# A fused four-layer graph network on one core: integers loaded first, input layer norm on ScalarE, first type sums ahead of the keys' product, first root product in three fp32r passes, one residual sum

## The chip, the cores and the metric

One core of a Trainium2 chip. The metric is the device time of one execution in microseconds; several runs of the same kernel are taken and their median is given. Times inside the execution are counted from the first instruction of the profiled one.

## The reference

Four pre-normalised graph layers with residuals over 128 nodes of 512 features and 2048 edges (`src`, `dst`, a type 0 to 7 and two weights for each edge). All are fp32.

```
h = max(layernorm(x), 0);  x = x + attention(h)     # k, q = h Wk, h Wq (256 wide), v = h Wv; edge biases from a gate
h = max(layernorm(x), 0);  x = x + rgcn2(h)
h = max(layernorm(x), 0);  x = x + relu(A_w (h U * s) Vt + bias)
h = max(layernorm(x), 0);  x = x + relu(N (h W^T + b))

rgcn(h) = segment_sum(coef[type] . (h basis)[src] * edge_weight, dst) + bias + h loop_w     # four bases, eight types
rgcn2(h) = rgcn(relu(rgcn(h)))                      # second layer with its own weights, without relu
```

The part `h loop_w` is called the root product here.

## The kernel before

Nodes lie on the 128 partitions, so every activation is one 128x512 tile. The sparse work is turned into products: for each chunk of 128 edges (16 chunks, `EC`) VectorE compares an iota with per-edge keys and writes rows of zeros and ones. `pair_rows(c)` (L461) writes `pair_oh`, 128x512; `type_rows(c)` (L466) writes `type_oh`, 128x256, which `weighted(c)` on ScalarE (L309) multiplies with the high and the low part of the edge weight into `type_n`; for chunks 8 to 15 `weighted_rows(c)` on VectorE (L472) does both at once. TensorE sums chunks in PSUM: `type_sums(c)` (four products, L698) into `ps_t0` and `ps_t1`, `gate_sums(c)` (L712) into `ps_g`.

An fp32 product takes four passes at TensorE. Where the kernel saves time it splits an operand in a rounded high half of type fp32r, written by ScalarE (`high0`, `high1`, L315), and the rest, written by VectorE in the place of the operand itself (`low0`, `low1`, L478), and adds three fp32r products: high by high, high by low, low by high. A weight of 512x512 is split in two halves (k, 0) and (k, 1) of 128x1024. In the first R-GCN layer the four bases `w0[1]` to `w0[4]` are split so; its root weight `w0[0]` is used whole, in fp32, by `loop0` (L793), whose left operand `h1_t` is the turned `h1`. The second layer's root product `loop1` (L801 to L803) is split.

Each engine has a program of its own, written out by hand; instructions of one engine run in that order, and counting semaphores tie the engines together. SyncE issues nearly all loads in one queue (L223 to L245): `x`, the edge integers, the small values, the four chunks of `wkq`, then the other weights.

The order at the start. VectorE computes mean and variance of `x` (`input_norm`, L494, L495), writes the centred and clipped `cen0` in two halves (L499), then the keys (L504 to L510), the split of the edge weights (L514, L515), rows for the first chunks, and the gate (from L529). ScalarE computes the standard deviation (L327), copies the turned `cen0` into `h_t` (L330), loads the table of Exp (L331), then `weighted(0)`, the gate's Exp (L334), `weighted(1)`, and takes the product of the keys and queries out of PSUM with the scale (`kq`, L338). TensorE runs 20 warm-up products with zeros (`keep_warm`, L676), turns `cen0` (L685), runs 3 more, then the keys' and queries' product (L724), `type_sums(0)`, the turn of `kq` (L729), `type_sums(1)`, `type_sums(2)`, `gate_sums`.

The order around the first root product. VectorE adds the attention output to `x1` (L577), takes its statistics, writes the weighted rows of chunks 11 to 15, the low half of `h1` (L593), `norm_row` (L597), `low0(1,0)`, `low0(1,1)`, the copy of `ps_t1` (L601), `low0(2,0)`, six `adj_lo` (L606), `low0(2,1)`. TensorE turns `h1` (L685), ends the type sums, and then:

```python
loop0((0, 1))
pe.wait_ge(S["mix_w_ready"], 2)
pe.wait_ge(S["h1_t_ready"], 2)
for i in range(2):
    pe.wait_ge(S[("t0_taken", "t1_taken")[i]], 1)
    mix(0, mix_banks[i], [(n, i) for n in range(3)]).then_inc(S["mix_done"], 1)
    last = mix(i, mix_banks[2], [(3, i)])
last.then_inc(S["mix_done"], 1)
loop0((2, 3)).then_inc(S["loop0_used"], 1)
```

Behind it come `aggregate` (L826 to L831), `first_bases` (L839 to L844) and `basis` (L851 to L853) of the first layer, and the same for the second. After the second layer VectorE adds `x1` in two 256-wide halves, each with an accumulated row sum (L651), forms the mean (L641), centres the lower half (L643) for TensorE's next turn, while ScalarE centres the upper half and sums the squares (L434, L435).

Of the kernel before, what the change touches and what calls it, by code (L numbers as in the profile page):

```python
# [44 lines left out]

NORM, W1, EK, EQ, IDXB, IDXM, S2, COMP, SMALLS = 0, 16, 32, 36, 40, 41, 42, 43, 51


def gnn_stack(nc: bass.Bass, x_d, ints_d, smalls_d, biases_d, rows_d, wkq_d, wv_d, conv_d, u_d, vt_d, w3_d, out_d):
    with ExitStack() as ctx:  # L50
# [34 lines left out]
        def tile(name, slot, dt=F32):  # L85
# [13 lines left out]
        w0_lo = [None] + [tile(f"w0_lo{k}", 2 + k, F32R) for k in range(1, BASES + 1)]  # L99
        w0_hi = [None] + [tile(f"w0_hi{k}", 7 + k, F32R) for k in range(1, BASES + 1)]  # L100
# [7 lines left out]
        h1_t = at("h1_t", [P, DC, P], F32, GATE_ROWS)  # L108
# [10 lines left out]
        ints = sb("ints", [P, 3, EC], I32)  # L119
        parts = sb("parts", [P, 2, EC], I32)  # L120
        keys = sb("keys", [P, 5, EC])
        smalls = sb("smalls", [P, SMALLS])
# [66 lines left out]
        names = """ld_ints ld_smalls ld_x ld_wv ld_split ld_u ld_vt ld_rows ld_bias3 stored  # L189
            iota_ready ident_ready eq_ready mix_w_ready gate_w_ready warm_ready eps_ready  # L190
            var0 std0 rstd0 cen0_ready cen0_turned h_t_ready norm_ready gate_z gate_e dstm_rows gate_hi_rows gate_lo_rows
# [3 lines left out]
            h1_ready h1_hi h1_lo h1_turned h1_t_ready mix_done adj_hi adj_lo norm_cols_ready  adj_t_ready  # L195
# [5 lines left out]
            table_ready chain_v chain_g""".split()  # L201
        S = {n: sem(n) for n in names}
        ld_wkq = [sem(f"ld_wkq{c}") for c in range(DC)]
# [48 lines left out]
        def _(pool):  # L252
# [18 lines left out]
            pool.wait_ge(S["ld_smalls"], 16)  # L271
# [29 lines left out]
        def _(act):  # L301
            def weighted(c):
                act.wait_ge(S["type_rows"], c + 1)
                if c == 0:
# [42 lines left out]
            act.activation(rows_hi[:], rows[:], ACT.Copy, scale=low_row[:]).then_inc(S["rows_masked"], 1)  # L347
            weighted(4)
# [103 lines left out]
        def _(dve):  # L452
# [16 lines left out]
            def weighted_rows(c):  # L469
                dve.wait_ge(S["t_used"], c - NORM_RING + 1)  # L470
# [9 lines left out]
            def low0(k, i):  # L480
                low_half(w0[k], w0_hi[k], w0_lo[k], S["w0_hi"], S["w0_lo"], k - 1, i)
# [10 lines left out]
            def input_norm():  # L492
                dve.wait_ge(S["ld_x"], 16)
                link(dve.bn_stats(stats[:, 0:6], x0[:]))  # L494
                dve.bn_aggr(stats[:, 6:8], stats[:, 0:6]).then_inc(S["var0"], 1)  # L495
                dve.wait_ge(S["var0"], 1)
                for i in range(2):
                    h = slice(i * HALF, (i + 1) * HALF)
                    dve.tensor_scalar(cen0[:, h], x0[:, h], stats[:, 6:7], 0.0, ALU.subtract, ALU.max).then_inc(S["cen0_ready"], 1)  # L499
# [6 lines left out]
            dve.scalar_tensor_tensor(keys[:, 0, :], rel, float(DSTL), parts[:, 0, :], ALU.mult, ALU.add)  # L506
            link(dve.scalar_tensor_tensor(keys[:, 1, :], parts[:, 0, :], -1.0, dst, ALU.mult, ALU.add))
            dve.scalar_tensor_tensor(keys[:, 3, :], keys[:, 1, :], float(P // DSTM), src, ALU.mult, ALU.add)
            dve.tensor_copy(keys[:, 4, :], parts[:, 0, :])
            link(dve.scalar_tensor_tensor(keys[:, 2, :], parts[:, 1, :], float(P // DSTL - 1), keys[:, 0, :], ALU.mult, ALU.add))  # L510
            dve.wait_ge(S["iota_ready"], 1)
            split = norm_hl[:, 0, :].bitcast(F32R)
            dve.wait_ge(S["ld_smalls"], 16)
            link(dve.tensor_copy(split, smalls[:, NORM:NORM + EC]))  # L514
            dve.tensor_tensor(norm_hl[:, 1, :], smalls[:, NORM:NORM + EC], norm_hl[:, 0, :], ALU.subtract).then_inc(S["norm_ready"], 1)  # L515
# [7 lines left out]
            dve.reciprocal(rstd[:, 0:1], std[:, 0:1]).then_inc(S["rstd0"], 1)  # L523
            low5 = iota[:, 0:DSTM].rearrange("p (o m) -> p o m", o=1).broadcast_to([P, EC, DSTM])
# [48 lines left out]
            weighted_rows(10)  # L573
            for i in range(2):
# [13 lines left out]
            for c in range(11, EC):  # L588
                weighted_rows(c)
            for i in range(2):  # L590
# [22 lines left out]
            low0(3, 0)  # L613
            low0(3, 1)
# [22 lines left out]
            def center(n, x):  # L637
# [3 lines left out]
                dve.tensor_scalar(neg_mean[:, n:n + 1], tot[:, n, 0:1], tot[:, n, 1:2], -1.0 / D, ALU.add, ALU.mult).then_inc(S[mean], 1)  # L641
# [7 lines left out]
            for i in range(2):  # L649
                h = slice(i * HALF, (i + 1) * HALF)  # L650
                dve.scalar_tensor_tensor(x2[:, h], ps_a[:, h], 1.0, x1[:, h], ALU.mult, ALU.add,  # L651
                                         accum_out=tot[:, 0, i:i + 1]).then_inc(S["x2_ready"], 1)
# [20 lines left out]
        def _(pe):  # L673
# [46 lines left out]
            keep_warm(3, ps_o)  # L720
# [5 lines left out]
            type_sums(0)  # L726
# [4 lines left out]
            type_sums(1)  # L731
# [57 lines left out]
            def loop0(chunks):  # L789
                pe.wait_ge(ld_conv[0], 16)  # L790
                for c in chunks:
                    pe.wait_ge(S["h1_t_ready"], c // 2 + 1)
                    last = pe.matmul(conv_acc[0][:], h1_t[:, c, :], w0[0][:, c, :], start=False, stop=False)  # L793
                return last

            def loop1():
                for c in range(DC):
                    pe.wait_ge(S["w1_lo"], 2 * BASES + c // 2 + 1)
                    pe.wait_ge(S["h2t_lo"], c // 2 + 1)
                    acc = conv_acc[1][:]  # L800
                    pe.matmul(acc, h2t_hl[:, 0, c, :], w1_hi[BASES][:, c, :], start=False, stop=False)  # L801
                    pe.matmul(acc, h2t_hl[:, 0, c, :], w1_lo[BASES][:, c, :], start=False, stop=False)
                    last = pe.matmul(acc, h2t_hl[:, 1, c, :], w1_hi[BASES][:, c, :], start=False, stop=(c == DC - 1))  # L803
                return last
# [158 lines left out]
```

## Time and profile before

| | us |
|---|---|
| median of 3 runs | 92.08 (91.84 to 92.08) |
| the profiled execution | 91.69 |
| its span, first to last instruction | 89.9 |
| TensorE busy with products | 85.5 |
| VectorE busy | 61.8 |
| ScalarE busy | 49.4 |
| GpSimd busy | 8.4 |

Between the profiled execution's time and its span lie 1.8 us outside of the instructions. Busy times overlap and are not to be added. A product's row holds its way through the array too, so rows of products lie over each other; the chain of waits gives each of them the time by which it moves the end.

### The profile page before, as it was taken

To read this page: it belongs to the slowest core of one execution; us is meant where nothing else is said; L and a number is where in the kernel's file an instruction comes from. 1 tells how busy PE (TensorE), PEld (TensorE's weight loads), DVE (VectorE), ACT (ScalarE), POOL (GpSimd) and SP (SyncE) were. 2 spreads that over 40 slices of the span, in tenths; PEclk is the share of its full clock that TensorE was granted. 3 is DMA by queue.
4 is the path that set the end of the run, shared out by engine and by line. 5 is a ranking of instruction groups with operands and counts; after the bars stand their busy time and mean duration, and the time that the engine had idled before them with its cause. 6 is when DMAs were issued, how large, how long until landed. Compare 5 with 4: busy or idle time off the path is not lost.

```text
span 89.9 us, 1185 instructions
## 1 busy us (share of the span) xinstructions
PE 85.5 (95%) x391; PEld 62.7 (70%) x391; DVE 61.8 (69%) x152; ACT 49.4 (55%) x99; POOL 8.4 (9%) x29
## 2 busy tenths in 40 slices
PE   5999999999999999999999999999999999999970
PEld 3754778774468888595888887688888875767830
DVE  0499999929678899939499998379997017154040
ACT  6069880389988799527599470299800006306200
POOL 6478400000000000000000000420000000000000
PEclk9999999999999999999999999999999999999998
DMA  2699999999999930000480089980000000000003
GB/s 35 194 351 268 378 398 388 389 382 384 365 227 363 385 141 0 0 0 0 130 344 0 15 313 369 363 339 1 0 0 0 7 0 0 0 0 0 0 0 117
DMA packets 8468, 14.94 MB, mean 166 GB/s; under 512 B 1164, under 2 KB 1420, under 8 KB 8463
## 3 DMA queue, kind: packets, MB, share of 16 engines
q1 hardware_dynamic: 8461, 14.87, 47.9%
q8 instruction: 3, 0.05, 0.2%
q14 instruction: 2, 0.02, 0.0%
q10 hardware_dynamic: 2, 0.00, 0.0%
HBM read 14.61 MB, written 0.26 MB: 165 GB/s over the span
## 4 chain that ended last, share of the span: by engine, by line
PE 93%; DVE 2%; issue 1%; ACT 0%; DVEq 0%
PE ps_t L698 17%; PE ps_o L676 5%; PE ps_g L712 4%; PE ps_a L724 4%; PE ps_b L754 4%; PE ps_o L793 4%; PE ps_s L909 2%; PE ps_s L676 2%; PE ps_o L852 2%; PE ps_o L851 2%; PE ps_o L853 2%; PE ps_a L839 2%; PE ps_a L840 2%; PE ps_a L853 2%; PE ps_a L852 2%; PE ps_o L844 2%
## 5 line engine op out<-in xcount | busy, mean ns | idle before, releaser
L478 DVE TENSOR_TENSOR w_lo<-w,w_hi 128x1024 fp32r<-128x1024 f32 x18 | 20.8, 1218 | 0.0
L315 ACT CAST w_hi<-w 128x1024 fp32r<-128x1024 f32 x18 | 17.9, 1064 | 0.0
L698 PE MATMUL ps_t<-pair_oh,type_n 128*128 128x512 f32 x64 | 16.6, 403 | 0.0
L698 PEld LDWEIGHTS ps_t<-pair_oh,type_n 128*128 128x128 f32 x64 | 11.7, 188 | 3.0 <-issue 0.5
L309 ACT ACTIVATE type_n<-type_oh,norm_hl 128x256 fp32r<-128x256 f32 x16 | 7.1, 497 | 4.0 <-DVE type_oh L466 3.9
L461 DVE TENSOR_SCALAR pair_oh<-iota,keys 128x512 fp32r<-128x512 f32 x16 | 6.7, 482 | 0.0
L434 ACT ACTIVATE r<-r,neg_mean 128x256 f32<-128x256 f32 x1 | 0.5, 508 | 10.1 <-DVE neg_mean L641 10.1
L298 POOL TENSOR_TENSOR r<-h_hl 128x256 f32<-128x256 f32 x2 | 1.4, 738 | 47.4 <-DVE h_hl L623 47.4
L472 DVE TENSOR_SCALAR type_n<-iota,keys,norm_hl 128x256 fp32r<-128x256 f32 x16 | 5.5, 405 | 0.0
L676 PE MATMUL ps_o<-zeros 128*128 128x256 bf16 x23 | 4.3, 363 | 1.1 <-DVE zeros L489 1.1
L676 PEld LDWEIGHTS ps_o<-zeros 128*128 128x128 bf16 x23 | 2.9, 131 | 2.0 <-DVE zeros L489 1.1
L651 DVE SCALAR_TENSOR_TENSOR r<-ps_a,x 128x256 f32<-128x256 f32 x2 | 0.8, 423 | 4.9 <-PE ps_a L803 4.9
L712 PE MATMUL ps_g<-pair_oh,gate_oh 128*96 128x512 f32 x16 | 4.1, 399 | 0.0
L793 PE MATMUL ps_o<-w,h_t 128*128 128x512 f32 x8 | 3.8, 592 | 0.0
L724 PE MATMUL ps_a<-wkq,r 128*128 128x512 f32 x8 | 3.7, 601 | 0.0
L754 PE MATMUL ps_b<-wv,r 128*128 128x512 f32 x8 | 3.6, 596 | 0.0
L851 PE MATMUL ps_o<-w_hi,g_hl 128*128 128x512 f32 x8 | 3.3, 414 | 0.0
L839 PE MATMUL ps_a<-w_hi,g_hl 128*128 128x512 f32 x8 | 3.2, 402 | 0.0
L712 PEld LDWEIGHTS ps_g<-pair_oh,gate_oh 128*96 128x96 f32 x16 | 2.5, 162 | 1.0
L852 PE MATMUL ps_o<-w_lo,g_hl 128*128 128x512 f32 x8 | 3.1, 394 | 0.0
L840 PE MATMUL ps_a<-w_lo,g_hl 128*128 128x512 f32 x8 | 3.1, 390 | 0.0
L853 PE MATMUL ps_o<-w_hi,g_hl 128*128 128x512 f32 x8 | 3.1, 390 | 0.0
(278 smaller groups left out, 176.3 us busy)
## 6 DMA issues: line engine op xcount, KB each, us to landing
w<-in_conv SPq DMA_DIRECT2D x10, 1024.0 KB, 11.1
wkq<-in_wkq SPq DMA_DIRECT2D x4, 256.0 KB, 3.9
wv<-in_wv SPq DMA_DIRECT2D x1, 1024.0 KB, 7.4
w<-in_w SPq DMA_DIRECT2D x1, 1024.0 KB, 7.7
r<-in_x SPq DMA_DIRECT2D x1, 256.0 KB, 2.6
bias<-in_biases SPq DMA_DIRECT2D x1, 256.0 KB, 9.5
out<-h SPq DMA_DIRECT2D x2, 128.0 KB, 1.7
rows<-in_rows SPq DMA_DIRECT2D x1, 132.0 KB
```

The costliest lines, as they stand in the source:

```text
L309: act.activation(type_n[:, c % NORM_RING, j, :], type_oh[:, c % ONES_RING, :], ACT.Copy, scale=norm_hl[:, j, c:c + 1]).then_inc(S["type_n_ ...
L315: act.copy(flat(w_hi[:, c, :]), flat(w[:, c, :])).then_inc(done, 1)
L461: dve.tensor_scalar(pair_oh[:, c, :], iota[:], keys[:, 3, c:c + 1], None, ALU.is_equal).then_inc(S["pair_rows"], 1)
L478: dve.tensor_tensor(flat(w_lo[:, c, :]), flat(w[:, c, :]), flat(w_hi[:, c, :]).bitcast(F32), ALU.subtract).then_inc(done, 1)
L676: pe.matmul(bank[:, 0:HALF], zeros[:, 0:P], zeros[:], start=True, stop=True)
L698: last = pe.matmul(ps_t[i][:], type_n[:, c % NORM_RING, j, i * P:(i + 1) * P], pair_oh[:, c, :], start=(c == 0 and j == 0), stop=(c == EC ...
L712: last = pe.matmul(ps_g[0:GATES * DSTM, :], gate_oh[:, c, :], pair_oh[:, c, :], start=(c == 0), stop=(c == EC - 1))
L724: last = pe.matmul(ps_a[:], h_t[:, c, :], wkq[:, c, :], start=(c == 0), stop=(c == DC - 1))
L754: last = pe.matmul(ps_b[:], h_t[:, c, :], wv[:, c, :], start=(c == 0), stop=(c == DC - 1))
L793: last = pe.matmul(conv_acc[0][:], h1_t[:, c, :], w0[0][:, c, :], start=False, stop=False)
L852: pe.matmul(acc, g_hl[:, 0, c, b, :], w_lo[k][:, c, :], start=False, stop=False)
L853: last = pe.matmul(acc, g_hl[:, 1, c, b, :], w_hi[k][:, c, :], start=False, stop=(stop and c == DC - 1))
```

## The change

- **Loads.** The edge integers and the small values become one transfer, `head`, issued first. `x` is loaded in two halves, the lower by SyncE behind `head`, the upper by ScalarE as its first instruction.
- **Input norm.** ScalarE does it: a pass over `x` with an accumulated sum gives the negative mean; two passes give `cen0`; after the copies of `h_t` a pass of squares with an accumulated sum gives the variance, then the root. VectorE has none of it and begins with the keys.
- **First type sums.** `weighted(0)` leaves ScalarE, `type_rows(0)` leaves VectorE; VectorE writes chunk 0 with `weighted_rows(0)`. TensorE runs `type_sums(0)` straight after the turn of `cen0`, in place of the three warm-up products, and `type_sums(1)` before the turn of `kq`.
- **First root product.** `w0[0]` is split as the bases are, by ScalarE behind `rows_hi` and by VectorE, `low0(0,0)` before `x1` and `low0(0,1)` behind the last weighted rows. The turned `h1` is split too (`h1t_hl`). `loop0` and `loop1` become one function `loop` with three fp32r products for each chunk.
- **Order on VectorE and ScalarE.** The copy of `ps_t1` moves to ScalarE; `low0(1,1)` moves behind the six `adj_lo`; `norm_row` moves behind `low0(3,0)`. A table `LOWS` gives the order in which the low halves come.
- **Residual sum.** The sum after the second R-GCN layer is one 512-wide instruction with one accumulator read; the mean needs one operand less.

```diff
             # SyncE
-            sp.dma_start(x0[:], x_d).then_inc(S["ld_x"], 16)
-            sp.dma_start(ints[:], ints_d).then_inc(S["ld_ints"], 16)
-            sp.dma_start(smalls[:], smalls_d).then_inc(S["ld_smalls"], 16)
+            sp.dma_start(head[:], head_d).then_inc(S["ld_head"], 16)
+            sp.dma_start(x0[:, 0:HALF], x_d[:, 0:HALF]).then_inc(ld_x[0], 16)
             # ScalarE
+            act.dma_start(x0[:, HALF:D], x_d[:, HALF:D]).then_inc(ld_x[1], 16)
             act.wait_ge(S["eps_ready"], 1)
             act.activation(table[:, 0:1], eps[:], ACT.Sqrt).then_inc(S["table_ready"], 1)
             act.dma_start(bias_r[:], biases_d[0:1, :]).then_inc(S["ld_rows"], 16)
-            act.wait_ge(S["var0"], 1)
-            act.activation(std[:, 0:1], stats[:, 7:8], ACT.Sqrt, bias=eps[:]).then_inc(S["std0"], 1)
+            for i in range(2):
+                act.wait_ge(ld_x[i], 16)
+            act.activation(r4[:], x0[:], ACT.Copy, scale=-1.0 / D, accum_out=stats[:, 0:1]).then_inc(S["mean0"], 1)
+            act.wait_ge(S["mean0"], 1)
+            for i in range(2):
+                h = slice(i * HALF, (i + 1) * HALF)
+                act.activation(cen0[:, h], x0[:, h], ACT.Relu, bias=stats[:, 0:1]).then_inc(S["cen0_ready"], 1)
             for i in range(2):
                 act.wait_ge(S["cen0_turned"], i + 1)
                 act.copy(flat(h_t[:, 2 * i:2 * i + 2, :]), h0_banks[i][:, 0:HALF]).then_inc(S["h_t_ready"], 1)
+            act.activation(r4[:], x0[:], ACT.Square, bias=stats[:, 0:1], accum_out=stats[:, 1:2]).then_inc(S["ssq0"], 1)
+            act.wait_ge(S["ssq0"], 1)
+            act.activation(std[:, 0:1], stats[:, 1:2], ACT.Sqrt, bias=eps[:], scale=1.0 / D).then_inc(S["std0"], 1)
             act.activation(table[:, 1:2], eps[:], ACT.Exp).then_inc(S["table_ready"], 1)
-            weighted(0)
...
             act.activation(rows_hi[:], rows[:], ACT.Copy, scale=low_row[:]).then_inc(S["rows_masked"], 1)
+            high0(0, 0)
+            high0(0, 1)
...
-                act.copy(flat(h1_t[:, 2 * i:2 * i + 2, :]), turn_banks[0][i][:, 0:HALF]).then_inc(S["h1_t_ready"], 1)
+                act.copy(flat(h1t_hl[:, 0, 2 * i:2 * i + 2, :]), turn_banks[0][i][:, 0:HALF]).then_inc(S["h1t_hi"], 1)
             high0(4, 1)
             act.wait_ge(S["t_half"], 1)
             act.copy(t_sb[:, 0, :], ps_t0[:]).then_inc(S["t0_taken"], 1)
+            act.wait_ge(S["t_used"], EC)
+            act.copy(t_sb[:, 1, :], ps_t1[:]).then_inc(S["t1_taken"], 1)
             # VectorE
-            input_norm()
-            dve.wait_ge(S["ld_ints"], 16)
+            dve.wait_ge(S["ld_head"], 16)
...
-            type_rows(0)
             pair_rows(0)
+            weighted_rows(0)
...
             weighted_rows(10)
+            low0(0, 0)
...
             for c in range(11, EC):
                 weighted_rows(c)
+            low0(0, 1)
+            for i in range(2):
+                dve.wait_ge(S["h1t_hi"], i + 1)
+                dve.tensor_tensor(flat(h1t_hl[:, 1, 2 * i:2 * i + 2, :]), turn_banks[0][i][:, 0:HALF],
+                                  flat(h1t_hl[:, 0, 2 * i:2 * i + 2, :]).bitcast(F32), ALU.subtract).then_inc(S["h1t_lo"], 1)
...
             low0(1, 0)
-            low0(1, 1)
-            dve.wait_ge(S["t_used"], EC)
-            dve.tensor_copy(t_sb[:, 1, :], ps_t1[:]).then_inc(S["t1_taken"], 1)
             low0(2, 0)
...
+            low0(1, 1)
             low0(2, 1)
...
-            for i in range(2):
-                h = slice(i * HALF, (i + 1) * HALF)
-                dve.scalar_tensor_tensor(x2[:, h], ps_a[:, h], 1.0, x1[:, h], ALU.mult, ALU.add,
-                                         accum_out=tot[:, 0, i:i + 1]).then_inc(S["x2_ready"], 1)
+            dve.scalar_tensor_tensor(x2[:], ps_a[:], 1.0, x1[:], ALU.mult, ALU.add,
+                                     accum_out=tot[:, 0, 0:1]).then_inc(S["x2_ready"], 2)
             # TensorE
             turn(cen0, h0_banks, "cen0_ready", "cen0_turned")
-            keep_warm(3, ps_o)
+            type_sums(0)
...
             last.then_inc(S["kq_done"], 1)
-            type_sums(0)
+            type_sums(1)
             pe.wait_ge(S["kq_taken"], 1)
...
-                    last = pe.matmul(conv_acc[0][:], h1_t[:, c, :], w0[0][:, c, :], start=False, stop=False)
+                    low_ready(w_ready, k, c)
+                    pe.wait_ge(S[xt_ready], c // 2 + 1)
+                    acc = conv_acc[layer][:]
+                    pe.matmul(acc, xt_hl[:, 0, c, :], w_hi[:, c, :], start=False, stop=False)
+                    pe.matmul(acc, xt_hl[:, 0, c, :], w_lo[:, c, :], start=False, stop=False)
+                    last = pe.matmul(acc, xt_hl[:, 1, c, :], w_hi[:, c, :], start=False, stop=(c == last_c))
```

## Rows read from the trace of the kernel before

**Rows 1.** Profile page, chain that ended last: shares of the span by engine.

```profile
PE 93%; DVE 2%; issue 1%; ACT 0%; DVEq 0%
```

**Rows 2.** Chain of waits in order of time: start us, us, what.

```profile
5.64 0.33 PE ps_o L676 x3
5.97 3.55 PE ps_a L724 x8
...
36.84 1.72 PE ps_o L793 x4
...
71.18 0.23 PE ps_a L801
```

**Rows 3.** Timeline, first ten microseconds: start us, us, instruction, [idle before <-releaser].

```profile
0.75 0.38 SPq L223 DMA_DIRECT2D r<-in_x  x1
...
1.07 0.51 ACTq L325 DMA_DIRECT2D bias_r<-in_biases  x1
1.18 0.42 SPq L224 DMA_DIRECT2D ints<-in_ints  x1
...
3.42 0.69 DVE L494 BATCH_NORM_STATS2 stats<-r 128x6 f32<-128x512 f32 x1 [2.40 <-DMA r<-in_x]
...
5.20 0.20 PEld L685 LDWEIGHTS ps_s<-ident,r 128*128 128x128 f32 x2
...
6.07 1.28 ACT L331 ACT_TABLE_LOAD   x1
...
7.36 0.20 ACT L331 ACTIVATE table<-eps 128x1 f32<-128x1 f32 x1
...
9.26 0.16 DVE L529 TENSOR_SCALAR gate<-gate 128x16 f32<-128x16 f32 x1
```

**Rows 4.** DMA issues by line: KB each, median us from issue to landing.

```profile
wkq<-in_wkq SPq DMA_DIRECT2D x4, 256.0 KB, 3.9
...
r<-in_x SPq DMA_DIRECT2D x1, 256.0 KB, 2.6
...
ints<-in_ints SPq DMA_DIRECT2D x1, 24.0 KB, 2.4
```

**Rows 5.** Timeline of ScalarE behind the second R-GCN layer.

```profile
75.00 0.51 ACT L434 ACTIVATE r<-r,neg_mean 128x256 f32<-128x256 f32 x1 [10.13 <-DVE neg_mean L641]
75.41 0.71 ACT L435 ACTIVATE r<-r,neg_mean 128x512 f32<-128x512 f32 x1
76.02 0.19 ACT L435 ACTIVATION_READ_ACCUMULATOR r<-r,neg_mean 128x1 f32 x1
```

**Rows 6.** Timeline of VectorE behind the second R-GCN layer.

```profile
73.94 0.43 DVE L651 SCALAR_TENSOR_TENSOR r<-ps_a,x 128x256 f32<-128x256 f32 x1 [4.88 <-PE ps_a L803]
...
74.63 0.08 DVE L651 DVE_READ_ACCUMULATOR r<-ps_a,x 128x1 f32 x1
74.75 0.21 DVE L641 TENSOR_SCALAR neg_mean<-tot 128x1 f32<-128x1 f32 x1
```

**Rows 7.** VectorE's groups by line and shape: busy us, mean ns, idle before.

```profile
L478 DVE TENSOR_TENSOR w_lo<-w,w_hi 128x1024 fp32r<-128x1024 f32 x18 | 20.8, 1218 | 0.0
...
L570 DVE SCALAR_TENSOR_TENSOR v_lo<-ps_b,rstd,v_hi 128x512 fp32r<-128x512 f32 x1 | 0.8, 751 | 0.7 <-ACT v_hi L363 0.7
...
L555 DVE TENSOR_SCALAR row_max<-row_max 128x1 f32<-128x1 f32 x1 | 0.2, 155 | 0.0
```

**Rows 8.** Timeline, 17 to 37 us: waits and weight loads around the changed work.

```profile
17.20 0.91 ACT L309 ACTIVATE type_n<-type_oh,norm_hl 128x256 fp32r<-128x256 f32 x2 [3.88 <-DVE type_oh L466]
...
18.63 0.97 PEld L750 LDWEIGHTS ps_s<-gate_w,r 96*128 96x128 f32 x8 [0.28 <-ACT r L350]
...
27.29 0.48 DVE L577 SCALAR_TENSOR_TENSOR x<-ps_s,row_sum,r 128x256 f32<-128x256 f32 x1 [0.88 <-PE ps_s L778]
...
32.35 0.37 PEld L685 LDWEIGHTS ps_x<-ident,h 128*128 128x128 f32 x2
...
36.45 0.41 PEld L793 LDWEIGHTS ps_o<-w,h_t 128*128 128x128 f32 x2
```

More of the change, by code:

```diff
@@ L44, with gnn_stack @@
 ARENA = ROWS + 12288
+LOWS = {"w0_lo": [(0, 0), (0, 1), (1, 0), (2, 0), (1, 1), (2, 1), (3, 0), (3, 1), (4, 0), (4, 1)],
+        "w1_lo": [(k, i) for k in range(BASES + 1) for i in range(2)]}
 NORM, W1, EK, EQ, IDXB, IDXM, S2, COMP, SMALLS = 0, 16, 32, 36, 40, 41, 42, 43, 51
-def gnn_stack(nc: bass.Bass, x_d, ints_d, smalls_d, biases_d, rows_d, wkq_d, wv_d, conv_d, u_d, vt_d, w3_d, out_d):
+INTS = 3 * EC
+def gnn_stack(nc: bass.Bass, x_d, head_d, biases_d, rows_d, wkq_d, wv_d, conv_d, u_d, vt_d, w3_d, out_d):
     with ExitStack() as ctx:
@@ L98, in gnn_stack @@
         w0 = [tile(f"w0_{k}", 2 + k) for k in range(BASES + 1)]
-        w0_lo = [None] + [tile(f"w0_lo{k}", 2 + k, F32R) for k in range(1, BASES + 1)]
-        w0_hi = [None] + [tile(f"w0_hi{k}", 7 + k, F32R) for k in range(1, BASES + 1)]
+        w0_lo = [tile(f"w0_lo{k}", 2 + k, F32R) for k in range(BASES + 1)]
+        w0_hi = [tile(f"w0_hi{k}", 7 + k, F32R) for k in range(BASES + 1)]
         w1 = [tile(f"w1_{k}", k) for k in range(BASES + 1)]
@@ L117, in gnn_stack @@
         rows_hi = at("rows_hi", [SPLIT_ROWS, D], F32R, TILE * 11)
-        ints = sb("ints", [P, 3, EC], I32)
+        head = sb("head", [P, INTS + SMALLS])
+        ints = head[:, 0:INTS].bitcast(I32).rearrange("p (a e) -> p a e", a=3)
+        smalls = head[:, INTS:INTS + SMALLS]
         parts = sb("parts", [P, 2, EC], I32)
         keys = sb("keys", [P, 5, EC])
-        smalls = sb("smalls", [P, SMALLS])
         ident = sb("ident", [P, P])
@@ L194, in gnn_stack @@
             att_max prob_ready mass_ready mass_hi mass_rows p_turned p_t_hi p_t_lo mass_t_ready rows_masked rows_split low_row_ready m_done x1_ready half1 var1 std1 rstd1 nmr_ready
-            h1_ready h1_hi h1_lo h1_turned h1_t_ready mix_done adj_hi adj_lo norm_cols_ready  adj_t_ready
+            h1_ready h1_hi h1_lo h1_turned h1t_hi h1t_lo mix_done adj_hi adj_lo norm_cols_ready  adj_t_ready
             w0_hi w0_lo loop0_used bases0_used agg0_done g0_hi g0_lo conv0_done
@@ L200, in gnn_stack @@
             l2_done x3_ready mean3 cen3_low cen3_high cen3_turned cen3_t_ready ssq3 std3 rstd3 w3_done y_low y_high l3_done x4_ready
-            table_ready chain_v chain_g""".split()
+            table_ready dst_key chain_v chain_g""".split()
         S = {n: sem(n) for n in names}
+        ld_x = [sem(f"ld_x{i}") for i in range(2)]
         ld_wkq = [sem(f"ld_wkq{c}") for c in range(DC)]
@@ L469, in weighted_rows @@
             def weighted_rows(c):
-                dve.wait_ge(S["t_used"], c - NORM_RING + 1)
+                if c >= NORM_RING:
+                    dve.wait_ge(S["t_used"], c - NORM_RING + 1)
                 for j in range(2):
@@ L490, in _ @@
             dve.memset(eps[:], LN_EPS).then_inc(S["eps_ready"], 1)
[L492 to L496, printed above, removed]
-                for i in range(2):
-                    h = slice(i * HALF, (i + 1) * HALF)
-                    dve.tensor_scalar(cen0[:, h], x0[:, h], stats[:, 6:7], 0.0, ALU.subtract, ALU.max).then_inc(S["cen0_ready"], 1)
-            input_norm()
             src, dst, rel = ints[:, 0, :], ints[:, 1, :], ints[:, 2, :]
-            dve.wait_ge(S["ld_ints"], 16)
+            split = norm_hl[:, 0, :].bitcast(F32R)
+            dve.wait_ge(S["ld_head"], 16)
             dve.tensor_scalar(parts[:, 0, :], dst, DSTM - 1, None, ALU.bitwise_and)
@@ L506, in _ @@
             dve.scalar_tensor_tensor(keys[:, 0, :], rel, float(DSTL), parts[:, 0, :], ALU.mult, ALU.add)
+            dve.tensor_copy(split, smalls[:, NORM:NORM + EC])
             link(dve.scalar_tensor_tensor(keys[:, 1, :], parts[:, 0, :], -1.0, dst, ALU.mult, ALU.add))
-            dve.scalar_tensor_tensor(keys[:, 3, :], keys[:, 1, :], float(P // DSTM), src, ALU.mult, ALU.add)
-            dve.tensor_copy(keys[:, 4, :], parts[:, 0, :])
-            link(dve.scalar_tensor_tensor(keys[:, 2, :], parts[:, 1, :], float(P // DSTL - 1), keys[:, 0, :], ALU.mult, ALU.add))
+            dve.scalar_tensor_tensor(keys[:, 2, :], parts[:, 1, :], float(P // DSTL - 1), keys[:, 0, :], ALU.mult, ALU.add)
+            dve.tensor_tensor(norm_hl[:, 1, :], smalls[:, NORM:NORM + EC], norm_hl[:, 0, :], ALU.subtract).then_inc(S["norm_ready"], 1)
+            link(dve.scalar_tensor_tensor(keys[:, 3, :], keys[:, 1, :], float(P // DSTM), src, ALU.mult, ALU.add))
+            dve.tensor_copy(keys[:, 4, :], parts[:, 0, :]).then_inc(S["dst_key"], 1)
             dve.wait_ge(S["iota_ready"], 1)
[L512 to L515, printed above, removed]
-            type_rows(0)
             pair_rows(0)
+            weighted_rows(0)
             dve.tensor_scalar(gate[:, 0, :], smalls[:, W1:W1 + EC], smalls[:, IDXB:IDXB + 1], smalls[:, IDXM:IDXM + 1],
@@ L613, in _ @@
             low0(3, 0)
+            dve.wait_ge(S["deg_std"], 1)
+            dve.reciprocal(deg[:, 2:3], deg[:, 1:2]).then_inc(S["deg_inv"], 1)
+            dve.wait_ge(S["deg_inv"], 1)
+            dve.tensor_scalar(norm_row[:], cnt_i[:], deg[:, 2:3], None, ALU.mult).then_inc(S["norm_row_ready"], 1)
             low0(3, 1)
@@ L640, in center @@
                 dve.wait_ge(S[x_ready], 2)
-                dve.tensor_scalar(neg_mean[:, n:n + 1], tot[:, n, 0:1], tot[:, n, 1:2], -1.0 / D, ALU.add, ALU.mult).then_inc(S[mean], 1)
+                if n == 0:
+                    dve.tensor_scalar(neg_mean[:, 0:1], tot[:, 0, 0:1], -1.0 / D, None, ALU.mult).then_inc(S[mean], 1)
+                else:
+                    dve.tensor_scalar(neg_mean[:, 1:2], tot[:, 1, 0:1], tot[:, 1, 1:2], -1.0 / D, ALU.add, ALU.mult).then_inc(S[mean], 1)
                 dve.wait_ge(S[mean], 1)
@@ L787, in _, with low_ready, loop @@
                 type_half(c, 1).then_inc(S["t_used"], 1)
-            def loop0(chunks):
-                pe.wait_ge(ld_conv[0], 16)
+            def low_ready(w_ready, k, c):
+                pe.wait_ge(S[w_ready], LOWS[w_ready].index((k, c // 2)) + 1)
+            def loop(layer, chunks, xt_hl, w_hi, w_lo, xt_ready, w_ready, k, last_c):
                 for c in chunks:
-                    pe.wait_ge(S["h1_t_ready"], c // 2 + 1)
-                    last = pe.matmul(conv_acc[0][:], h1_t[:, c, :], w0[0][:, c, :], start=False, stop=False)
[L794 to L803, printed above, removed]
+                    low_ready(w_ready, k, c)
[4 more added lines that the diff above has]
+                    last = pe.matmul(acc, xt_hl[:, 1, c, :], w_hi[:, c, :], start=False, stop=(c == last_c))
                 return last
@@ L874, in _ @@
                 basis(1, b, w1_hi, w1_lo, "w1_lo", b, False)
-            loop1().then_inc(S["conv1_done"], 1)
+            loop(1, range(DC), h2t_hl, w1_hi[BASES], w1_lo[BASES], "h2t_lo", "w1_lo", BASES, DC - 1).then_inc(S["conv1_done"], 1)
             pe.wait_ge(S["ld_rows"], 16)
@@ L939 @@
         "x": i["x"],
-        "ints": np.stack([i[k].reshape(P, EC) for k in ("src", "dst", "edge_type_8")], axis=1),
-        "smalls": np.concatenate([
+        "head": np.concatenate([
+            np.ascontiguousarray(i[k].reshape(P, EC)).view(np.float32) for k in ("src", "dst", "edge_type_8")] + [
             i["edge_weight"].reshape(P, EC), i["edge_weight1"].reshape(P, EC), halves(i["L0_gnn_Ek"]), halves(i["L0_gnn_Eq"]),
```

50 lines of the change are left out of this document (23 added, 27 removed).

## The prediction

> **What bounds the kernel now.** I read the chain of waits first [rows 1, 2]: 93% of it is TensorE, and apart from some tenths at the start, at the second root layer and in the last 16 us its pieces follow each other without a gap. So a TensorE instruction that goes away is worth its own time, as long as what comes next in TensorE's order is ready; work on VectorE and ScalarE costs nothing until TensorE waits for it. I therefore looked for three things: what leaves TensorE's order, which of its operands arrive later than before, and which come just in time today. The timeline of the first microseconds [rows 3] and the DMA issues [rows 4] serve the start; the timelines around the second residual sum [rows 5, 6] serve the tail and give durations of the kind of ScalarE work that the change adds at the start; the groups by line [rows 7] price the added VectorE work; the places where TensorE's operands are close to late are in [rows 8].
>
> **Root product of the first layer.** Removed: four fp32 products, two before and two after the mixing, each pair 1.72 us of the chain (two such pieces, one shown [rows 2]): 3.44. Added: twelve fp32r products of the same shape. The second layer's root product already has twelve of them, 0.23 each (one shown [rows 2]): 2.76. Term: -0.68 if their operands are there.
>
> The operands cost other engines. ScalarE rounds `w0[0]` in two halves while it waits 3.9 us for `type_oh` [rows 8]; at about 1 us a half (the profile page gives 1064 ns over 18 of them) this fits. VectorE subtracts them, 1.22 each [rows 7]. The first goes in front of `x1`, where VectorE idles 0.88 for TensorE [rows 8]; minus the overlap of 0.07 between such instructions, 1.15 against 0.88 makes `x1`, and all up to `h1`, some 0.25 late. TensorE reaches the turn of `h1` at 32.35 [rows 8]; `h1` was written at 31.23 (ScalarE's two halves from 30.14, 1.09 together), so this is covered by 1.1. The second goes behind the last weighted rows (they end at 33.3 before, so 33.5 to 34.8), then VectorE waits for the high halves of the turned `h1`: ScalarE comes to them at 35.05 before, so about 35.3, writes 0.42 each as in the second layer, and VectorE subtracts 0.41: ready at about 36.2. TensorE loads its weights for the root product at 36.45 [rows 8]. That is 0.2 to 0.3 of cover, the thinnest in this part.
>
> Behind it VectorE loses the copy of `ps_t1` (0.69) to ScalarE and `norm_row` to a later place. `low0(1,0)` and `low0(2,0)` then end near 39.5, before the first `adj_lo`, which today starts at 39.68 after an idle 0.98; `low0(1,1)` behind the six `adj_lo` ends near 42.8, needed by TensorE's third chunk of the first bases at about 46; `norm_row` ends near 48, needed at 49.8. ScalarE's `ps_t1` copy ends near 38.0; the mixing asks for it near 39.2. I cost all this at nothing; the cover is these differences.
>
> **Start.** Removed from TensorE: three warm-up products, 0.33 [rows 2], from 5.64 to 5.97. `type_sums(0)` is moved ahead of the keys' product and `type_sums(1)` ahead of its transposes; both orders hold the same products, so the moves themselves cost nothing if the operands are there. What shifts is when the turn of `cen0` may begin.
>
> Before: `x` is issued at 0.75 and lands 2.6 later [rows 3, 4]; VectorE starts at 3.42, and TensorE loads the second pair of the turn at 5.20 [rows 3]. So 1.78 from start to turn. After: the integers and small values go out first as one transfer; half of `x` follows in the slot of today's `ints`, issued at 1.18, the other half on ScalarE's queue at about 0.75. A 24 KB transfer lands after 2.4, the 256 KB one after 2.6 [rows 4]; I take 2.5 for 128 KB: 3.68, so ScalarE starts at about 3.75. It needs a 512-wide pass with an accumulator (0.71 and 0.19, 0.80 from start to end, by the square of the second layer norm), then two centrings, 0.41 apart and the last 0.51 long [rows 5]: 1.72, and the step to TensorE. Hence the turn's second pair at 5.52 to 5.55, 0.35 late. After it TensorE went through the warm-up until 5.97; now it goes straight to `type_sums(0)`, at 5.99. Term: +0.35 - 0.33 = +0.02. Bounds: landing after 2.35 or 2.6 gives -0.13 to +0.12; nothing in this trace prices a large load on ScalarE's queue (see the rivals).
>
> Is `type_sums(0)` fed? The head lands near 3.15. VectorE took from 5.07 to 6.46 for keys and the split of the norms; from 3.15 on that ends by 4.6, `pair_rows(0)` is 0.48, the two weighted rows 0.73: 5.7 at the latest, before 5.99.
>
> ScalarE now has a longer line between the turn and the keys: copies of `h_t` to 6.2, the square (0.80), the root (0.29), the Exp table (1.28), Exp (0.20), the gate's Exp (0.20): gate ready at 9.1; today VectorE takes it up at 9.26 [rows 3], so the gate rows and all `pair_rows` behind them are not late. Then `weighted(1)` ends at 10.0, and the keys' product (5.99, four pieces of 0.23, 3.55 as [rows 2]) at 10.4 to 10.5. After it ScalarE needs 0.69 for `kq` and 0.89 for `weighted(2)`: 12.0, while TensorE wants these rows at about 12.0 too. A stall of 0 to 0.2 here is in the range, not in the sum. Further on TensorE waits 0.28 for ScalarE's `gates_sb` at 18.63 [rows 8], which hangs on VectorE's `pair_rows`; as these come 0.1 sooner, neither gain nor loss.
>
> The Trainium skill (ScalarE: Activation LUTs, section "What ACT_TABLE_LOAD costs") speaks against a chain of Sqrt, table load and Exp: it puts a switch of tables at 1283 ns plus about 1380 ns of drain. This trace has the 1.28, and the next ACTIVATE 0.01 behind it [rows 3]; no drain shows. By the rows the gate is ready at 9.1, by the page at 10.5.
>
> **Residual sum.** Two 256-wide sums with an accumulator read each run from 73.94 to 74.71; the mean follows at 74.75 and takes 0.21 [rows 6]. One 512-wide sum: 0.43 plus 256 more columns. The nearest row of that width is 0.75 with a scale operand more [rows 7], so 0.70; its accumulator ends near 74.64, 0.07 sooner. The mean without its second operand: 0.16, as the scaling of `row_max` [rows 7], 0.05 sooner. Term: -0.12. Bounds: +0.05 (0.75 and a further step) and -0.15. Whatever it gains is passed on, as TensorE's turn waited 0.19 for VectorE there; beyond 0.19 the warm-up products would hide it.
>
> **Sum.** -0.68 + 0.02 - 0.12 = -0.78. The profiled execution took 91.69 (89.9 span, 1.8 around it): 90.9. The median of the runs shown is 92.08, 0.39 above it: 91.3.
>
> **The rivals.** (a) The added work on ScalarE and VectorE makes the root product's operands late: its two low halves or the turned ones miss 36.45. Against it stand 0.2 of cover and idle time on both engines; for it, that the cover is thin. If all of the 0.68 goes, 92.0.
> (b) The other side, slower: the half of `x` on ScalarE's queue lands late. That queue has carried only a 2 KB row here. If it takes the 3.9 of a `wkq` block [rows 4] from the 1.07 at which ScalarE issues today [rows 3], `x` is complete at 4.97, 1.2 later than ScalarE's 3.75, and nothing between the turn and the gate absorbs it: 92.5. It decides from 4.5 on.
> (c) `x` in two queues lands sooner than one block (by 3.4), and the warm-up's 0.33 is gained in full: 91.0, or 90.8 with a better tail.
> (d) The table switch, now behind the square and the root, holds ScalarE once more for as long as the load itself, 1.28 [rows 3]: gate at 10.4, VectorE's rows 1.15 later than today's 9.26, and with them `gates_sb` and TensorE: 92.08 - 0.78 + 1.15 = 92.4. The 0.01 between load and next ACTIVATE leaves it 1 in 100. The page of the Trainium skill named above speaks for such a hold.
> (e) TensorE has 0.2 to 0.4 more idle time before 6 us. The granted clock of the stretches up to 84 us is 1.00 today; a fall to the lower of the two levels would double the keys' product: over 94. Nothing here shows one; 2 in 100.
>
> **How the numbers follow.** The forecast 0.63, with 91.0 to 91.6 as its own range; (a) 0.09; (b) 0.08, half of it near no change; (c) 0.15; (d) and (e) 0.03; 0.02 for what I don't see. A measurement of this kernel can tell about 0.3% (0.28 us) from no change: faster is under 91.8. Faster: the forecast, (c) and part of (a), 0.78; within 0.3%: most of (a), half of (b), 0.13; slower 0.09. The range 90.7 to 91.9 goes from (c) to nearly all of (a).
>
> **What would show it.** In the profile after: the root product's twelve pieces at 0.23 in two blocks of 1.38, with no LDWEIGHTS waiting for `h_t` or `w_lo`; ScalarE's first pass over `x` at 3.6 to 3.9; the first `type_sums` directly behind the turn, at 5.8 to 6.1; the gate's first VectorE instruction not after 9.3; `gates_sb` released as today; neg_mean some 0.1 after one 0.70 sum. Wrong it would be if ScalarE's first pass starts after 4.2, if TensorE's row behind the turn waits for `type_n`, or if the root product's first block waits for VectorE.

## The result, and the profile after

| | before | after |
|---|---|---|
| median of 4 runs, us | 92.08 (91.84 to 92.29) | 91.19 (90.56 to 91.46) |
| ratio, 95% interval | 1 | 0.9888 (0.9839 to 0.9936) |
| profiled execution, us | 91.69 | 90.93 |
| its span, us | 89.9 | 89.1 |

The forecast was 91.3, faster; the profiled execution was forecast at 90.9. That this execution hit 90.9 to 0.03 us is partly luck: a second profiled execution of the same kernel took 91.44, as shown below. Six more runs of the changed kernel on another occasion gave a ratio of 0.9895 (0.9854 to 0.9936).

The chain of waits after, in order of time (start us, us, what), answers to [rows 2]:

```profile
1.06 4.42 PE ps_o L689 x20
5.48 0.22 PE ps_x L698 x2
5.70 0.22 PE ps_s L698 x2
5.92 0.93 PE ps_t L713 x4
6.85 3.43 PE ps_a L739 x8
...
11.72 1.11 PE ps_t L713 x4
12.83 0.94 PE ps_g L727 x4
...
36.78 0.23 PE ps_o L811
...
38.15 0.74 PE ps_a L818 x6
...
40.12 0.23 PE ps_o L811
...
41.50 0.46 PE ps_t L836 x2
```

The same places of the chain before, as far as they are not in [rows 2]:

```profile
1.06 3.82 PE ps_o L676 x20
...
10.96 1.85 PE ps_t L698 x8
12.81 0.93 PE ps_g L712 x4
...
40.52 1.72 PE ps_o L793 x4
42.23 0.46 PE ps_t L826 x2
```

It is still a chain of TensorE (93%, as in [rows 1]). The two chains side by side say where the time came from. The gate sums start at 12.83 (before 12.81): nothing net from the start. The first root product starts at 36.78 (36.84), 0.06 sooner. Its two blocks run 36.78 to 38.15 and 40.12 to 41.50, 2.75 together instead of 3.43, and `aggregate` starts at 41.50 (42.23): 0.73 sooner. The span ends 0.8 sooner. So nearly all of the gain is in four products.

The timeline of the first ten microseconds after answers to [rows 3]:

```profile
0.74 0.41 ACTq L328 DMA_DIRECT2D r<-in_x  x1
0.75 0.38 SPq L229 DMA_DIRECT2D head<-in_head  x1
...
1.19 0.41 SPq L230 DMA_DIRECT2D r<-in_x  x1
...
3.65 0.63 ACT L334 ACTIVATE r<-r 128x512 f32<-128x512 f32 x1 [0.97 <-DMA r<-in_x]
...
4.41 0.91 ACT L338 ACTIVATE r<-r,stats 128x256 f32<-128x256 f32 x2
...
5.09 0.37 PEld L698 LDWEIGHTS ps_x<-ident,r 128*128 128x128 f32 x2
5.31 0.40 PE L698 MATMUL ps_x<-ident,r 128*128 128x128 f32 x2
5.43 0.25 PEld L698 LDWEIGHTS ps_s<-ident,r 128*128 128x128 f32 x2
...
7.44 1.28 ACT L345 ACT_TABLE_LOAD   x1
...
8.73 0.20 ACT L345 ACTIVATE table<-eps 128x1 f32<-128x1 f32 x1
...
9.08 0.17 DVE L537 TENSOR_SCALAR gate<-gate 128x16 f32<-128x16 f32 x1
```

ScalarE starts on `x` at 3.65, and the two centrings begin at 4.41, half a microsecond each: `cen0`'s lower half is there at 4.92. TensorE's first product of the turn comes at 5.31 all the same. No wait stands at that row: TensorE itself is not free, as the chain has the 20 warm-up products up to 5.48. The prediction had not looked at that. The first type sums follow the turn without a wait, and the gate is taken up by VectorE at 9.08 (9.26 before).

Two more differences lie between the first type sums and the gate sums. Before, the second pair of weights for the keys' product waited for its load; after, no such wait stands there and the product takes 3.43 instead of 3.55. And after, the third type sums wait for `weighted(2)`, which ScalarE writes behind `kq`: they take 1.11, where the second and the third took 0.92 each before. They now follow the turn of `kq` at once; before, `type_sums(1)` stood in between. The row before, then the row after:

```profile
6.46 0.52 PEld L724 LDWEIGHTS ps_a<-wkq,r 128*128 128x128 f32 x2 [0.34 <-DMA wkq<-in_wkq]
```

```profile
11.86 0.53 PEld L713 LDWEIGHTS ps_t<-pair_oh,type_n 128*128 128x128 f32 x3 [0.15 <-ACT type_n L314]
```

This stall of 0.17 to 0.19 is in the chain of all ten profiled executions with the new start (third type sums 1.09 to 1.11).

The timeline around the first root product after, for [rows 8]:

```profile
35.55 0.42 DVE L602 TENSOR_TENSOR h1t_hl<-ps_x,h1t_hl 128x256 fp32r<-128x256 f32 x1 [0.98 <-ACT h1t_hl L401]
...
36.40 0.19 PEld L811 LDWEIGHTS ps_o<-w_hi,h1t_hl 128*128 128x128 f32 x1
```

The low half of the turned `h1` is written by 35.97, TensorE asks at 36.40: 0.43 of cover (time to spare), and VectorE had waited 0.98 for ScalarE before it.

### The profile page after: what moved, and what is told of

Its sections match the earlier page's. It is cut to its first block, busy times and chain, and to the rows that moved or that the text cites. A ratio compares the mean times of both kernels' runs of the same rounds, so it can differ in the third digit from the quotient of the medians.

```text
span 89.1 us, 1195 instructions
## 1 busy us (share of the span) xinstructions
PE 84.8 (95%) x392; PEld 63.7 (71%) x392; DVE 63.2 (71%) x150; ACT 53.3 (60%) x106; POOL 8.0 (9%) x29
## 4 chain that ended last, share of the span: by engine, by line
PE 93%; DVE 2%; issue 1%; ACT 0%; DVEq 0%
PE ps_t L713 17%; PE ps_o L689 5%; PE ps_g L727 4%; PE ps_b L768 4%; PE ps_a L739 4%; PE ps_s L919 2%; PE ps_o L862 2%; PE ps_o L861 2%; PE ps_s L689 2%; PE ps_a L849 2%; PE ps_o L863 2%; PE ps_a L850 2%; PE ps_a L862 2%; PE ps_a L863 2%; PE ps_o L854 2%; PE ps_a L854 2%
## 5 line engine op out<-in xcount | busy, mean ns | idle before, releaser
L496 DVE TENSOR_TENSOR w_lo<-w,w_hi 128x1024 fp32r<-128x1024 f32 x20 | 23.3, 1216 | 0.0
L320 ACT CAST w_hi<-w 128x1024 fp32r<-128x1024 f32 x20 | 19.9, 1061 | 0.6 <-DMA w<-in_conv 0.6
L314 ACT ACTIVATE type_n<-type_oh,norm_hl 128x256 fp32r<-128x256 f32 x14 | 6.2, 500 | 0.4 <-DVE type_oh L483 0.4
L490 DVE TENSOR_SCALAR type_n<-iota,keys,norm_hl 128x256 fp32r<-128x256 f32 x18 | 6.2, 405 | 0.0
L664 DVE SCALAR_TENSOR_TENSOR r<-ps_a,x 128x512 f32<-128x512 f32 x1 | 0.7, 692 | 5.0 <-PE ps_a L813 5.0
L849 PE MATMUL ps_a<-w_hi,g_hl 128*128 128x512 f32 x8 | 3.2, 402 | 0.0
L861 PE MATMUL ps_a<-w_hi,g_hl 128*128 128x512 f32 x8 | 3.1, 389 | 0.0
```

Source lines behind the costliest of these rows:

```text
L320: act.copy(flat(w_hi[:, c, :]), flat(w[:, c, :])).then_inc(done, 1)
L496: dve.tensor_tensor(flat(w_lo[:, c, :]), flat(w[:, c, :]), flat(w_hi[:, c, :]).bitcast(F32), ALU.subtract).then_inc(done, 1)
L861: pe.matmul(acc, g_hl[:, 0, c, b, :], w_hi[k][:, c, :], start=False, stop=False)
```

## The experiments

The theory is that of the sum: TensorE's order sets the end, the root product gives its own 0.68, the tail about 0.1, the start nothing. The first rival is that the new start carries the gain and the split only moves waiting elsewhere. A second question came from the rows above: what the 20 warm-up products cost. Ratios are to the kernel before, run on the same chip in between (the first four kernels on one occasion, the next four on a second and on another chip, the last two on a third, on the first chip again); differences between kernels are differences of ratios times 92.1 us. Such a difference carries the uncertainty of both ratios, 0.3 to 0.5 us.

**The changed kernel again.** No edit.

> The changed kernel itself, for a comparison on one chip. By the sum of the prediction it is 0.78 us faster than the kernel before. Its four runs so far lie between 90.56 and 91.46; if that spread comes from when the 20 warm-up products end, the spread shows here again and the row of the first turn of cen0 moves with it.

Ratio 0.9895, 0.97 us faster; single runs from 90.54 to 91.67. The chain at the start of its profiled execution (91.44 us):

```profile
1.06 4.45 PE ps_o L689 x20
5.51 0.43 PE ps_x L698 x2
5.94 0.43 PE ps_s L698 x2
6.36 1.06 PE ps_t L713 x4
```

The pairs of the turn take 0.43 instead of 0.22, and the type sums start 0.44 later than in the execution above, which was 0.51 us shorter. ScalarE was 0.2 earlier here (3.45), so between these two executions the difference is TensorE's own. It is not when the 20 products end, as expected (5.48 and 5.51), but how fast TensorE runs behind them.

The 20 products took 3.82 in the chain before, 4.42 and 4.45 after. Before, the first ones stand 0.21 apart and the last 0.11, which for 256 columns is 1.2 and 2.4 GHz; in the two executions after, all stand 0.21 apart. The profile's view gives a granted clock of 1.00 for these stretches, but it takes time without a clock record as full. The trace's first clock record, with 1.00, begins at 4.09 us before and at 5.32 in the execution above, where the spacing changes; the execution here has no record. So the prediction's reading of 1.00 for the stretches up to 84 us says nothing of the first 4 us. TensorE had run products without a gap from 1.06 us until each of the two rises. The moment of the rise differs from execution to execution; the Trainium skill (TensorE: Matmul & The Clock Gate, Part 1) says so as well, and these rows agree.

**The fp32 root product back.**

```diff
-            high0(0, 0)
-            high0(0, 1)
...
-            low0(0, 0)
...
-            low0(0, 1)
...
-            loop(0, (0, 1), h1t_hl, w0_hi[0], w0_lo[0], "h1t_lo", "w0_lo", 0, None)
+            loop0((0, 1))
```

> The changed kernel with the first root product back in four fp32 products and none of the split of w0[0] and of the turned h1. Theory (each part is worth what it takes from TensorE's order): 0.67 us slower than the changed kernel, so 0.1 to 0.2 us faster than the kernel before. Rival (the gain comes from the start, and the split only moves waiting to VectorE and ScalarE): within 0.2 us of the changed kernel, because VectorE has 4 and ScalarE 2 instructions less.

Ratio 0.996 (0.9933 to 0.9988): 0.60 us slower than the changed kernel, and 0.37 faster than the kernel before, more than the 0.1 to 0.2 expected. By the times alone the rival's 0.2 is not quite excluded, as the size is blurred by the spread of the start. The chain decides for the theory: the two blocks are back at 1.72 each, and `aggregate` starts at 42.15 instead of 41.50, though the gate sums start at nearly the same place (12.86 and 12.83):

```profile
36.76 1.72 PE ps_o L812 x4
...
42.15 0.46 PE ps_t L835 x2
```

**The start alone.** The edit above, and:

```diff
-            dve.scalar_tensor_tensor(x2[:], ps_a[:], 1.0, x1[:], ALU.mult, ALU.add,
-                                     accum_out=tot[:, 0, 0:1]).then_inc(S["x2_ready"], 2)
+            for i in range(2):
+                h = slice(i * HALF, (i + 1) * HALF)
+                dve.scalar_tensor_tensor(x2[:, h], ps_a[:, h], 1.0, x1[:, h], ALU.mult, ALU.add,
+                                         accum_out=tot[:, 0, i:i + 1]).then_inc(S["x2_ready"], 1)
```

The mean takes the second row sum as an operand again.

> The changed kernel with the fp32 root product and with two residual sums: what is left is the new start and the moves of norm_row, the low half (1,1) and the copy of ps_t1. Theory: within 0.15 us of the kernel before, because the warm-up's 0.33 us that went is paid by x landing 0.35 us later. Rival (the start carries the gain): 0.5 us or more faster than the kernel before.

Ratio 0.9974 (0.9946 to 1.0002): 0.24 us faster, with no change inside the interval. That is more than the theory's 0.15, but the interval holds both. It excludes the rival's 0.5 us only just; with the run before it, the split is the larger part. What the three moves in VectorE's and ScalarE's order do by themselves is not tested.

**Sixteen warm-up products.**

```diff
-WARM = 20
+WARM = 16
```

> The changed kernel with 16 warm-up products in place of 20. In its profile the last of the 20 reaches to 5.48 us and the first turn of cen0 stands behind it, although ScalarE wrote cen0's lower half by 4.92. Theory (the warm-up now ends the wait): the turn moves up to about 5.0 and the kernel is 0.1 to 0.4 us faster than the changed kernel, with less spread between runs. Rival (cen0 or the weighted rows of chunk 0 end the wait): no difference over 0.1 us, or slower, if TensorE's clock rises later for it: then the products before 7 us stand further apart in the profile.

Ratio 0.9856 (0.9828 to 0.9884), 90.83 us: 0.36 us faster than the changed kernel on the same chip, single runs from 90.58 to 91.17. The chain of its profiled execution no longer begins in TensorE:

```profile
1.18 2.29 DMA r<-in_x
3.50 0.73 ACT r L334 x2
4.25 0.52 ACT r L338
4.90 0.41 PE ps_x L698 x2
5.31 0.34 PE ps_s L698 x2
5.65 0.93 PE ps_t L713 x4
```

Load, ScalarE's pass, its first centring, turn, type sums: now `cen0` ends the wait, and the type sums start at 5.65 instead of 5.92 or 6.36. The theory's numbers hold. The 0.36 lies inside the uncertainty of the two ratios; what speaks for it beside them is the chain and the smaller spread. Part of the step from 6.36 is the clock's: its record has the rise at 4.79 here, ahead of the turn.

**The fp32 root product with 16 products.**

```diff
-WARM = 20
+WARM = 16
...
-            loop(0, (0, 1), h1t_hl, w0_hi[0], w0_lo[0], "h1t_lo", "w0_lo", 0, None)
+            loop0((0, 1))
```

and the rest of the edit shown with the first fp32 root product.

> 16 warm-up products and the fp32 root product of the kernel before, all else as in the changed kernel. The comparison with 20 warm-up products was blurred by the spread of the start. Theory: 0.67 us slower than the changed kernel with 16 (twelve pieces of 0.23 against 3.44), so about 0.5 us faster than the kernel before, ratio 0.993. Rival (part of the split's gain is lost in waits): 0.4 us or less slower than it.

Ratio 0.9941 (0.9913 to 0.9968), 0.78 us slower than the changed kernel with 16, which ran on another chip. In its profiled execution 0.22 of the difference lies ahead of the gate sums (12.77 instead of 12.55): the first type sums took 1.18 instead of 0.93, as the rows of chunk 0 came 0.33 later. With the 0.60 above, the split is worth 0.6 to 0.8 by the times, with some 0.4 of uncertainty on each, and 0.68 to 0.70 by the chains; no wait at the split products shows in them.

**The kernel before with 16 products.** In the kernel before:

```diff
-WARM = 20
+WARM = 16
```

> The kernel before with 16 warm-up products in place of 20 and nothing else. Theory (before, cen0 comes at 4.80 and 5.15 and the warm-up ends at 4.88 at the earliest, at about 5.3 where TensorE's clock rises later; the three products behind the turn also stay): 0.0 to 0.3 us faster than the kernel before. Rival (fewer warm-up products are worth the same 0.4 us in any kernel): 0.4 us or more faster.

Ratio 0.9984 (0.9963 to 1.0005): 0.15 us. In the kernel before, `cen0` comes at the end of the 20 products, so the shorter row is worth less there; in these runs what the products cost is mostly a cost of the new start. No change lies inside the interval too; the rival's 0.4 does not.

**The three products put back.** With `WARM = 16`:

```diff
             turn(cen0, h0_banks, "cen0_ready", "cen0_turned")
+            keep_warm(3, ps_o)
             type_sums(0)
```

> The changed kernel with 16 warm-up products, and the three products that the change took out put back between the turn of cen0 and the first type sums. Theory (behind the turn TensorE has no wait, as the rows of chunk 0 are written by 5.46): 0.33 us slower than with 16 alone, if the clock is up by then; up to 0.64 if it is not. Rival (the first type sums wait for their rows anyway): no difference over 0.1 us.

Ratio 0.9884 (0.986 to 0.9907): 0.26 us slower than 16 alone, for 0.33 in its chain (5.89 to 6.22). The intervals of the two overlap, so by time alone this is not settled; the chain shows the products on it. The turn ahead of them took 0.24 longer here than with 16 alone, as the clock rose at 5.67 and not at 4.79.

**The lower half of `x` first.** With `WARM = 16`:

```diff
-            sp.dma_start(head[:], head_d).then_inc(S["ld_head"], 16)
             sp.dma_start(x0[:, 0:HALF], x_d[:, 0:HALF]).then_inc(ld_x[0], 16)
+            sp.dma_start(head[:], head_d).then_inc(S["ld_head"], 16)
```

> The changed kernel with 16 warm-up products, with the lower half of x issued before the integers. x lands 0.4 us sooner and the integers 0.4 us later. Theory: the turn of cen0 moves up by at most 0.4 us to the end of the 16 products, but the rows of chunk 0 come at 5.9 and the first type sums wait for them: 0.2 to 0.3 us slower than with 16 alone. Rival (x is what the start waits for): 0.3 us faster than with 16 alone.

Ratio 0.9937 (0.9914 to 0.996): 0.75 us slower than 16 alone. The side was right, the size and one step were not: `x` did not land sooner. The DMA issues of this run (KB, us to landing):

```profile
r<-in_x ACTq DMA_DIRECT2D x1, 128.0 KB, 2.9
r<-in_x SPq DMA_DIRECT2D x1, 128.0 KB, 2.7
head<-in_head SPq DMA_DIRECT2D x1, 49.5 KB, 2.7
```

In the changed kernel the same three take 2.4, 2.4 and 2.2. ScalarE starts at 3.76 instead of 3.50, the head lands late as well, and the chain goes through it:

```profile
1.19 2.66 DMA head<-in_head
4.16 0.38 DVE keys L515
...
6.00 0.34 DVE type_n L490
6.47 1.20 PE ps_t L713 x4
```

The type sums wait for their rows until 6.47. With integers first, 16 products and nothing put ahead of them, the chain has them at 5.62 to 5.65; in two of the three profiled executions they hold a wait of 0.16 or 0.20 for rows of chunk 0.

**Twelve warm-up products.**

```diff
-WARM = 20
+WARM = 12
```

> The changed kernel with 12 warm-up products in place of 20. With 16 the turn of cen0 follows cen0 itself, not the warm-up any more. Theory (the warm-up is out of the way from 16 on, and cen0 ends the wait): within 0.15 us of 16 products, ratio to the kernel before about 0.986. Rival (the gap that opens before the turn lets TensorE's clock rise later): the turn and the first type sums stand further apart than with 16, and it is 0.3 us or more slower than that.

Its six runs lie between 90.53 and 92.99, median 92.2: five lie more than 1.5 us above the lowest, which is as good as with 16, so no ratio is given. The chain of its profiled execution (92.08 us):

```profile
4.93 0.66 PE ps_x L698 x2
5.60 0.43 PE ps_s L698 x2
6.02 1.71 PE ps_t L713 x4
7.73 3.77 PE ps_a L739 x8
```

The four type sums stand 0.43 apart, 512 columns at 1.2 GHz, where they stood 0.23 apart with 16. The theory fails, and the rival fits: TensorE idled 1.1 us before the turn in this execution, and the clock's record has the rise at 8.27 us, where the five profiled executions of the new start with 16 products have it between 4.13 and 5.67. That the gap made it late is likely by the five long runs, but rests on one trace.

**Two residual sums with 16 products.** With `WARM = 16`:

```diff
-            dve.scalar_tensor_tensor(x2[:], ps_a[:], 1.0, x1[:], ALU.mult, ALU.add,
-                                     accum_out=tot[:, 0, 0:1]).then_inc(S["x2_ready"], 2)
+            for i in range(2):
...
```

The mean takes the second row sum as an operand again.

> The changed kernel with 16 warm-up products and the two 256-wide residual sums of the kernel before. Theory: 0.12 us slower than with 16 alone; in the profile the mean follows the last product of the second layer 0.1 later. Rival (the single wide sum saves nothing, as its accumulator is read later): the same place in the profile within 0.03.

Ratio 0.9835 (0.9813 to 0.9857), inside the interval of 16 alone: the times can't show it, and its own is even a little lower. The profile can. VectorE's rows with two sums, the last product of the root layer beginning at 72.68:

```profile
73.10 0.42 DVE L666 SCALAR_TENSOR_TENSOR r<-ps_a,x 128x256 f32<-128x256 f32 x1 [4.88 <-PE ps_a L815]
...
73.92 0.21 DVE L654 TENSOR_SCALAR neg_mean<-tot 128x1 f32<-128x1 f32 x1
...
74.17 0.35 DVE L658 TENSOR_SCALAR r<-r,neg_mean 128x256 f32<-128x256 f32 x1
```

and with one sum and 16 products, that product beginning at 72.44:

```profile
72.94 0.69 DVE L664 SCALAR_TENSOR_TENSOR r<-ps_a,x 128x512 f32<-128x512 f32 x1 [4.95 <-PE ps_a L813]
...
73.67 0.15 DVE L654 TENSOR_SCALAR neg_mean<-tot 128x1 f32<-128x1 f32 x1
...
73.86 0.35 DVE L658 TENSOR_SCALAR r<-r,neg_mean 128x256 f32<-128x256 f32 x1
```

From the last product's start to the centring: 1.49 with two sums, 1.42 with one. The tail is worth 0.07.

## Why the prediction was right, point by point

**Root product: -0.68 forecast.** Measured -0.68 in the chain and 0.60 and 0.78 by the two runs with the fp32 products back. Rival (a) didn't come: the cover was 0.43, not 0.2 to 0.3, because ScalarE's rounded copies of the turned `h1` took 0.36 and 0.37, not the 0.42 that I took from the second layer, and VectorE came to `x1` at 27.40 (27.29 before) rather than 0.25 late. `low0(2,0)` ended at 39.24, just before the first `adj_lo` (39.28); the tightness there was real.

**Start: +0.02 forecast.** By the gate sums +0.02 in the profiled execution, -0.24 with an interval that holds 0 by the run of the start alone. That the profiled execution hits the forecast is luck: several terms that were wrong or left out cancel. The 128 KB halves landed 2.2 to 2.4 after their issue, at or below the quick end of my bounds, and ScalarE started at 3.45 to 3.65 in all runs with this order of loads, not at 3.75. The whole `cen0` was so 0.15 to 0.36 sooner than I had it. But the step "now it goes straight to `type_sums(0)`" left out that TensorE had to end its 20 warm-up products before the turn. These end at 4.88 in the chain before and at 5.48 to 5.51 in the four profiled executions of the new start with 20 products. They took back what the load gave: the second weight load of the turn came at 5.43 and 5.52, where I had put 5.52 to 5.55. Where the clock then rose later still, the turn added 0.44. Behind the turn, the keys' product was 0.12 shorter, which I did not have, and the wait for `weighted(2)` came at 0.17 to 0.19, where I had 0 to 0.2 in the range and nothing in the sum. Further on, the wait for `gates_sb` fell from 0.28 to 0.19, where I had no change. Rival (c) is what appears when the products are shortened: 0.36 us by the times, with that wait still in it.

**Table switch.** The gate was ready at 9.05 (forecast 9.1), the ACTIVATE behind the table load started 0.01 after it, as in [rows 3]. Rival (d) and the drain that the Trainium skill states (ScalarE: Activation LUTs, "What ACT_TABLE_LOAD costs") don't show in this kernel; the measured 0.01 decides.

**ScalarE's queue.** Rival (b) didn't come: its half of `x` took the same 2.4 as SyncE's.

**The clock.** Rival (e) didn't come: behind the rise no fall shows within the span after. But it took the clock to be up from the start, which the clock's record doesn't show. The changed kernel can meet the rise of TensorE's clock with products that count: the turn at half the rate cost 0.44 in one of its profiled executions.

**Residual sum: -0.12 forecast, 0.07 measured.** The wide sum took 0.69 for 0.70, and the mean 0.15 for 0.16. But the wide sum starts 0.50 after the last product's start, a narrow one 0.42 after it, which eats the gain of the sum; what is left is the shorter mean. So the size of this term was off by 0.05, inside its bounds.

## What to carry to other kernels

Where TensorE's order sets the end, count what leaves that order and check each operand of what comes next; work added to waiting engines was free here with 0.4 us of cover, while one operand left without cover, the rows of `weighted(2)`, cost about 0.18. Dummy products ahead of the first real one are part of the order too: here they did best when they ended shortly before the first operand arrived (16), not later (20), and not 1.1 us before it (12), where the real products began at the lower clock. When a load is moved up, look at what else is then in flight at the same moment.

## What the runs showed that I had not expected

- The row of dummy products has a good length in between: 12, 16 and 20 of them gave medians of 92.2, 90.83 and 91.30 us, and the spread of six single runs each was 2.46, 0.59 and 1.13 us. Other lengths were not run.
- Two 128 KB halves of `x` issued at the same moment on two queues needed 2.7 and 2.9 us to land; with the second issued 0.44 us later, behind a smaller transfer, 2.4 each. Why stays open.
- A 512-wide sum out of PSUM started 0.06 to 0.08 us later after the same release than a 256-wide one. Why stays open.
- Short VectorE instructions differ from execution to execution: the first key took 0.40 in the changed kernel's profile and 0.18 with 16 products, the same instruction on the same data. What goes with it in all ten profiled executions of the new start is which engine began first: where VectorE began the key up to 0.05 us ahead of GpSimd's copies of `eq_b` (three executions) it took 0.17 or 0.18, where it began with them or up to 0.05 us behind (seven) 0.38 to 0.42. After the second case the rows of chunk 0 were written some 0.3 us later, which with 16 products held the first type sums up by 0.2. No run moved the copies, so the cause is not shown.
